# First batch of a state-space and expert block: a third PSUM bank for the states' transposes, C's columns ahead of the D products, an early table load, low halves two states on

### What does this kernel compute?

```python
# state-space layer: z = layernorm(x), input = ctx
x = einsum('ed,bld->bel', in_proj_w, hidden_states)
u = silu(causal_conv4(x, conv_w) + conv_b)
x_dbl = einsum('ke,bel->bkl', x_proj_w, u)           # dt_lo (16 rows), B (16), C (16)
delta = softplus(einsum('er,brl->bel', dt_proj_w, dt_lo) + dt_proj_b)
A = -exp(A_log)
state = state * exp(d_t[..., None] * A) + (d_t * u_t)[..., None] * B_t[:, None, :]
y_t = einsum('ben,bn->be', state, C_t)
y = (y + D * u) * silu(z)
x = x + tanh(g_xattn) * y
# feed-forward layer on layernorm(x)
output = _expert_ffn(x, Ws1, Wsg, Ws2)
for e in range(7):
    output = output + _expert_ffn(x, W1[e], Wg[e], W2[e]) * w_e[..., None]
x = x + tanh(g_ffn) * output
```

### Which lines change?

The states' transposes of the first batch go round three banks, `ps_mid[0]`, `ps_mid[1]` and `ps_y[2]`, which was a bank of `in_proj`; `in_proj` keeps `ps_y[1]` alone once the loop runs. Within a state TensorE now does three transposes, the half product of `in_proj`, the first sum, the fourth transpose and the other three sums. The transposes of C (`ccols`) come before the D products. ScalarE runs a Tanh on one column before it waits for the first data. The low half of a weight piece is made after the scans of the state two after its high half's, not one.

```diff
-        ps_mid = [ctx.enter_context(nc.psum_tensor(f"ps_mid{i}", [P, L], F32)) for i in range(2)]
+        ps_mid = [ctx.enter_context(nc.psum_tensor(f"ps_mid{i}", [P, L], F32)) for i in range(2)] + [ps_y[2]]
...
+        def stage_bank(m, et):
+
+            q = T * (m - 1) + et
+            pair = T + AHEAD
+            return (ps_y[1 + q % 2], q - 2) if q < pair else (ps_y[1], pair - 2 if q == pair else q - 1)
...
+        FIRST_BANKS = [p % 2 for p in range(NFIRST)] + [q % 3 for q in range(T * DS)] + [i % 2 for i in range(T)]
...
-                    bank = ps_y[1 + et % 2]
-                    if T * (m - 1) + et >= 2 and 0 in part:
-                        pe.wait_ge(in_staged, T * (m - 1) + et - 1)
+                    bank, before = stage_bank(m, et)
+                    if before >= 0 and 0 in part:
+                        pe.wait_ge(in_staged, before + 1)
...
-            front(0, "xproj", "dt0", "dt1", "dt2", "dt3")
+            front(0, "xproj", "dt0", "dt1", "dt2", "dt3", "ccols")
             pe.wait_ge(setup_a, 2 + T)
             for i in range(T):
                 first_init(i)
-            front(0, "ccols", "z0")
+            front(0, "z0")
...
             for n in range(DS):
-                state_to_rows(0, n, 0)
-                for i in range(1, T):
-                    state_to_rows(0, n, i)
-                    first_add(n, i - 1)
-                first_add(n, T - 1)
+                if n == 0:
+                    state_to_rows(0, n, 0)
+                    state_to_rows(0, n, 1)
+                    pe.wait_ge(in_staged, T + AHEAD)
+                    state_to_rows(0, n, 2)
+                else:
+                    for i in range(3):
+                        state_to_rows(0, n, i)
                 q = AHEAD + n // 2
                 if q < 2 * T:
                     in_proj(2 + q // T, q % T, (n % 2,))
+                first_add(n, 0)
+                state_to_rows(0, n, 3)
+                for i in range(1, T):
+                    first_add(n, i)
...
+            act.wait_ge(setup_v, 1)
+            act.activation(first_act[:], ones[:], ACT.Tanh)
             act.wait_ge(conv_ld, 16 * NCONV)
...
-                if n <= 3 * T:
-                    first_low((n - 1) // T, (n - 1) % T)
+                if 0 <= n - 2 < 3 * T:
+                    first_low((n - 2) // T, (n - 2) % T)
```

More of the change, by code:

```diff
@@ L116, in gated_block @@
         pause = sb("pause", [P, 1])
+        first_act = sb("first_act", [P, 1])
         rank = sb("rank", [P, T, NE])
@@ L205, in gated_block @@
         first_sum = sem("first_sum")
-        mid_done = [sem(f"mid_done{i}") for i in range(2)]
-        mid_read = [sem(f"mid_read{i}") for i in range(2)]
+        mid_done = [sem(f"mid_done{i}") for i in range(3)]
+        mid_read = [sem(f"mid_read{i}") for i in range(3)]
         split_st = [[sem(f"split{n}_st{j}") for j in range(T)] for n in "1g2"]
@@ L234, in gated_block @@
         FIRST_FRONT = ["xproj", "dt0", "dt1", "dt2", "dt3", "ccols", "z0", "z1", "z2", "z3"]
-        MID_FIRST = len(FIRST_FRONT) + T * DS + T
+        NFIRST = len(FIRST_FRONT)
         MID_TURN = len(FRONT) + T * DS + T + 2
-        assert MID_FIRST % 2 == 0 and MID_TURN % 2 == 0
+        FIRST_BANKS = [p % 2 for p in range(NFIRST)] + [q % 3 for q in range(T * DS)] + [i % 2 for i in range(T)]
+        MID_FIRST = [FIRST_BANKS.count(bank) for bank in range(2)]
+        assert NFIRST % 2 == 0 and MID_TURN % 2 == 0
         def mid(m, place):
-            o = place + (2 if some(m) else 0)
-            before = o // 2 + (MID_FIRST // 2 + MID_TURN // 2 * (m - 1) if some(m) else 0)
-            return o % 2, before
+            if not some(m):
+                bank = FIRST_BANKS[place]
+                return bank, FIRST_BANKS[:place].count(bank)
+            return place % 2, 1 + place // 2 + MID_FIRST[place % 2] + MID_TURN // 2 * (m - 1)
         def taken(m, place):
@@ L250, in mid_router @@
         def mid_router(b, place):
-            return place, MID_FIRST // 2 + MID_TURN // 2 * b
+            return place, MID_FIRST[place] + MID_TURN // 2 * b
         def front_names(m):
@@ L824, in stage @@
             def stage(m, et):
-                bank, q = ps_y[1 + et % 2], T * (m - 1) + et
+                bank, q = stage_bank(m, et)[0], T * (m - 1) + et
                 if q >= 2:
```

### Where does the old version spend its time?

One profiled execution on the slowest core, in us unless ns is written; L12 is line 12 of the kernel. 1 busy time (PEld: TensorE's weight loads), 2 busy tenths in 40 slices (PEclk: granted clock), 3 DMA queues, 4 the chain that ended last, 5 costly groups with the idle time before them and its releaser, 6 DMA issues.

```text
span 1489.9 us, 18123 instructions
## 1 busy us (share of the span) xinstructions
PE 1401.8 (94%) x6290; PEld 1080.6 (73%) x6290; DVE 1053.2 (71%) x1271; ACT 512.3 (34%) x859; POOL 430.7 (29%) x224
## 2 busy tenths in 40 slices
PE   8778889999999989999999979999999999999999
PEld 4444466777777767777778857777777878888887
DVE  6788876898899874689999864689999853222222
ACT  4766635444433323433233123433233111111111
POOL 0000023678777711123232211123233211111111
PEclk8899989999999999999999989999999999999999
DMA  6234414756776664455555554455555554655552
GB/s 207 78 134 148 163 43 147 283 206 236 248 254 227 219 231 130 153 186 177 178 183 174 193 213 129 155 184 178 179 185 174 189 174 161 205 194 193 186 169 84
DMA packets 90797, 266.38 MB, mean 179 GB/s; under 512 B 11472, under 2 KB 11600, under 8 KB 90336
## 3 DMA queue, kind: packets, MB, share of 16 engines
q1 hardware_dynamic: 85472, 258.39, 51.4%
q10 hardware_dynamic: 5248, 6.96, 1.3%
HBM read 207.39 MB, written 57.93 MB: 178 GB/s over the span
## 4 chain that ended last, share of the span: by engine, by line
PE 70%; DVE 18%; issue 5%; ACT 5%; DMA 0%; POOL 0%; ACTq 0%; DVEq 0%; POOLq 0%
PE ps_hg L464 19%; PE ps_h L464 18%; PE ps_y L464 12%; PE ps_y L616 7%; DVE st L1148 7%; PE ps_mid L542 5%; DVE y_rows L1154 3%; PE ps_h L534 2%; ACT dA L807 2%; DVE st L1139 1%; DVE u L1028 1%; PE ps_mid L512 1%; DVE h_tmp L1274 1%; DVE h_tmp L1269 1%; PE ps_mid L508 1%
## 5 line engine op out<-in xcount | busy, mean ns | idle before, releaser
L1425 POOL TENSOR_TENSOR h_lo<-h_tmp,h_hi 128x512 fp32r<-128x512 f32 x128 | 281.1, 2196 | 780.2 <-ACT h_hi L879 780.2
L464 PE MATMUL ps_h<-x_hi,w_split 128*128 128x512 f32 x1024 | 352.7, 406 | 9.6 <-issue 5.3
L464 PE MATMUL ps_hg<-x_hi,wg_split 128*128 128x512 f32 x1024 | 351.3, 404 | 0.0
L1148 DVE TENSOR_TENSOR_SCAN st<-dA,st 128x1024 f32<-128x1024 f32 x128 | 296.6, 2328 | 0.0
L464 PE MATMUL ps_y<-w_split,h_hi 128*128 128x512 f32 x1024 | 256.5, 398 | 1.2 <-ACT h_hi L879 1.2
L464 PEld LDWEIGHTS ps_h<-x_hi,w_split 128*128 128x128 f32 x1024 | 196.2, 192 | 52.0 <-issue 7.5
L879 ACT ACTIVATE h_hi<-h_tmp 128x512 fp32r<-128x512 f32 x128 | 81.0, 632 | 433.2 <-DVE h_tmp L1274 433.2
L464 PEld LDWEIGHTS ps_hg<-x_hi,wg_split 128*128 128x128 f32 x1024 | 196.9, 192 | 41.4 <-issue 0.2
L1269 DVE SCALAR_TENSOR_TENSOR h_tmp<-h_tmp,ps_h 128x512 f32<-128x512 f32 x128 | 87.8, 686 | 185.7 <-ACT h_tmp L873 185.3
L464 PEld LDWEIGHTS ps_y<-w_split,h_hi 128*128 128x128 f32 x1024 | 189.0, 189 | 40.0 <-ACT h_hi L879 2.4
L464 PE MATMUL ps_hg<-x_lo,wg_split 128*128 128x512 f32 x512 | 203.0, 396 | 0.0
(11 more groups left out here) (140 smaller groups left out, 1120.5 us busy)
## 6 DMA issues: line engine op xcount, KB each, us to landing
w_split<-split_scratch SPq DMA_DIRECT2D x192, 512.0 KB, 4.9
wg_split<-split_scratch SPq DMA_DIRECT2D x96, 512.0 KB, 4.3
split_scratch<-w_split SPq DMA_DIRECT2D x64, 512.0 KB, 4.2
b_all<-xd_scratch SPq DMA_DIRECT2D x64, 256.0 KB, 3.9
split_scratch<-wg_split SPq DMA_DIRECT2D x32, 512.0 KB, 3.1
w_raw<-in_W_dram SPq DMA_DIRECT2D x14, 1024.0 KB, 7.9
wg_raw<-in_Wg_dram SPq DMA_DIRECT2D x7, 1024.0 KB, 10.0
dA<-in_x_dram SPq DMA_DIRECT2D x4, 1024.0 KB, 7.6
```

What stands on the lines that cost most here:

```text
L464: mm = pe.matmul(out_, lhs[a], rhs[c], start=first and q == 0, stop=last and q == len(sides) - 1)
L1148: dve.tensor_tensor_scan(flat[1], flat[0], flat[1], 0.0, ALU.mult, ALU.add).then_inc(scan_done, 1)
L1425: pool.tensor_tensor(h_lo[:, j, :], h_tmp[j % 2][:], h_hi[:, j, :].bitcast(F32), ALU.subtract).then_inc(hl_ready, 1)
```

### What were the times without the change?

| what | value |
|---|---|
| median of three runs | 1487.75 us |
| profiled execution, its own time | 1491.74 us |
| its span | 1489.9 us |
| busy, share of the span | PE 94%, DVE 71%, ACT 34%, POOL 29% |
| chain that ended last, by engine | PE 70%, DVE 18%, issue 5%, ACT 5% |
| 100 to 120 us, busy in 20 us | PE 17.10, DVE 15.83, ACT 14.00; granted TensorE clock 0.91 |
| 30 to 40 us, busy in 10 us | PE 10.00, DVE 4.94, ACT 4.10; granted clock 0.67 |
| 220 to 260 us, busy in 40 us | PE 39.78, DVE 26.86, ACT 25.05; granted clock 0.96 |

### Faster or slower?

The edit saved 1.6% of the run time.

The kernel after took 1464.34 us (median of four, 1462.22 to 1466.30), the kernel before 1488.32 us beside it (1487.33 to 1489.44). The ratio is 0.9838, 95% interval 0.9821 to 0.9855: faster by 24.0 us. The profiled execution of after took 1462.22 us with a span of 1460.4 us.

A forecast was written before the change was run, and what follows sets the result against it. The prediction took VectorE's waits for ScalarE's high halves to hold the state loop, and TensorE to bound what follows the first batch. Gains of 16.5 + 5 + 1.2 = 22.7 us from 1487.75 gave 1465 us, range 1460 to 1474.

The forecast's parts named there:

- state loop: First batch's loop over states: VectorE's waits go and it sets the pace; 16 to 17 us gained, 16.5 in the sum.
- C's transposes: Front of the first batch: with C ahead of the D products, ScalarE reads C's columns sooner; 5 us gained.
- table load: Start of the front: ScalarE's 1.28 us load at 8.43 us moves under the input's load; 1.2 us gained.
- the waits before the low halves: State loop: VectorE waits 18.2 us for ScalarE's high halves before twelve low halves; two states on, these are long done.
- a help that would let the new pace hold: State loop: third bank and half product between transposes and sums take out TensorE's waits for ScalarE; no separate gain given.
- The pace: State loop: VectorE, with 7.24 us of own work, sets a pace of 7.3 to 7.5 us a state.
- TensorE's 7.6 us busy a state: State loop, partly at the lower clock: if this becomes the pace, the loop gives 15 us.
- the new bound: Front: with C first, the D products' end, about 1 us later at about 38.2 us, bounds VectorE's start, against 43.19.
- The strongest way to slower: State loop: fourth transpose behind first sum and half product, TensorE at lower clock, passes 8.84 us a state; 1492 us; slower 0.02.
- The stage behind: After the first batch, the first 200 us: bound by TensorE, should only start earlier; no gain of its own.

### Why the time was forecast right and the main cause wrong

The forecast was 1465 us, from a sum of 16.5 (state loop), 5 (C's transposes) and 1.2 us (table load); measured were 1464.34 us, and 19.0, 4.6 and 1.17 us.

The main cause of the measured outcome: TensorE may now transpose three tiles of a state before its first sum, which waits for ScalarE, and a third PSUM bank takes the third of them. With that part of the change alone (third bank and order) the kernel took 1473.46 us against 1490.04 us, 16.6 us; the whole change gave 24.0 us. The stretch from state 1's first scan to the first sum read fell from 126.3 to 109.2 us.

**The step that failed: the waits before the low halves are the cost, and making the low halves two states on removes them.** For a piece of weights ScalarE makes a high half and VectorE, which needs it, the low half. The prediction read 18.2 us of idle time before VectorE's low halves, released by ScalarE's high halves, as the loop's loss. With the low halves moved and nothing else, the kernel took 1488.66 us against 1490.04 us (ratio 0.9993, interval 0.9983 to 1.0002), and 15.9 us of wait stood before the next instruction, for TensorE's transposes. The idle time told how much faster VectorE is than the turn of the two other engines, not what held it. The prediction took the bank and the order for a help that would let the new pace hold; they were the cause, and the low halves added 1.9 us on top of them, about the one wait of 1.79 us left at the first low half. The size came out near because VectorE's own pace, 7.24 us a state, was the floor in either reading, so the right total is no sign of a right cause: the wrong one had the same 18.2 us in it.

How the old turn cost what it did, from the traces. In the kernel before, a pair of states took 16.03 us where the granted clock was 1.00 and 17.68 to 17.72 us where it was 0.90, against 14.48 us of VectorE. So of 3.2 us lost in a pair of the slower kind about 1.55 us were the turn itself: TensorE sums a tile before it transposes the next one, so ScalarE stands 1.14 and 0.61 us a state for the third and the fourth tile, and its decays and high half come between. The other 1.65 us or so were TensorE at its lower level, 1.2 of 2.4 GHz: after it had stood 2.12 us for ScalarE, a tile's sum took 2.07 us instead of 1.02 to 1.13. The stand alone does not decide this: after the same 2.12 us in the next pair the sum took 1.13 us. At full clock the wait before the low half is 1.45 us; six of these are 8.7 of the 18.2 us, so about half of the loss was the turn and about half came where the clock was low (an estimate from these figures). In the kernel after the granted clock is 1.00 from 40 to 160 us. With two banks and only the half product moved into that gap, in one run, the clock was 1.00 from 60 to 160 us too, a pair took 15.5 us and the stretch 115.3 us. With three banks in the old order nothing was won, 127.6 us; with three transposes ahead and the half product left late, all of it, 107.3 us. So the moved half product helps where the old order stays, and is not needed where three transposes go ahead. Whether the new order would do as much with two banks stays open, as no run has it.

Why a pair with two banks and the half product moved still takes 1.0 us more than VectorE's work: the transposes are late by 0.95 us once a pair, the third and fourth still behind the first and second sum. This is read from the timeline; no run takes it apart further.

The Trainium skill, page "Perfetto Trace Analysis", section "Optimizing Tensor Performance", says that independent matmul groups should rotate through different PSUM banks, so that the reading of one overlaps the matmuls of the next. The kernel before rotated through two. The runs agree for a third where the program's order lets the rotation work (109.2 us of stretch with it, 126.3 us before) and show its limit: three banks in the old order gave 127.6 us.

**The pace, forecast at 7.3 to 7.5 us a state.** It was 7.24 us, VectorE's floor. Against the middle of the forecast, 7.4 us, that is 0.16 us a state, 1.9 us for twelve states (an estimate), and so most of the 2.5 us by which the loop gained more than 16.5 us. The caution behind the forecast was TensorE's 7.6 us busy a state; that included work at the lower clock, and at 1.00 its busy time in the kernel after is 12.52 us a pair, 6.3 us a state.

**C's transposes ahead of the D products, forecast 5 us.** Near: 4.6 us. ScalarE read C's columns at 31.19 us instead of 38.22, and VectorE's product of delta and u, which starts the scans, began at 37.39 us instead of 43.19, 5.80 us earlier, of which 1.17 us had come from the table load. The forecast had the end of the D products as the new bound. In the kernel after it was: they ended at 37.30 us (forecast about 38.2 us without the table load's 1.2 us, so about 37.0 us with it). In the runs with the same front but three banks in the old order, two banks, or the half product late, the D products ended at 36.27, 36.80 and 36.25 us, and VectorE began at 36.55, 36.94 and 36.58 us without a wait, so there its own chain was the later one. The D products, like this start, vary from run to run with the granted clock (0.65 to 0.83 from 30 to 40 us): the old front began the product at 41.72 to 43.19 us in three runs, the new one at 36.55 to 37.79 us in five. The gain of the whole front is thus known to about 1 us, on average 5.4 us (an estimate from these runs).

**The table load under the input's load, forecast 1.2 us.** Right: 1.17 us at the first SiLU product, out of a load of 1.28 us. The Trainium skill, page "ScalarE: Activation LUTs", section "What ACT_TABLE_LOAD costs", gives about 1283 ns for the load itself, and the row shows 1.28 us. It adds about 1380 ns of draining for every switch to a different set; the two loads later in the front, before the logarithms and before the exponentials, show none of it: in the kernel after, the second starts at 35.30 us, 0.01 us behind the logarithms, and the exponentials start at 36.60 us, 0.02 us behind the load. The whole front by itself, both parts without the loop's change, gave 4.6 us in one run.

**The strongest way to slower, 1492 us.** It needed TensorE at its lower clock in the loop. The opposite came: the granted clock was 0.85 to 0.91 from 60 to 120 us and from 140 to 160 us in the kernel before, and 1.00 from 40 to 160 us in the kernel after.

**The stage behind was to be only earlier.** The medians differ by 24.0 us, the first batch by 25.5 us in the profiled executions; the interval of the ratio, about 5 us wide, covers that difference, so no effect on the stage behind is shown.

### What carries over to other kernels?

Idle time before an instruction names who released it last, not who sets the pace: when three engines hand work round and none is busy throughout, look whether the waiting engine stands in the chain of waits at all. Here VectorE did not, and letting it ask one state later moved the wait and not the time. A further buffer pays only if the program's order lets the producer fill it before it waits for the consumer, so order and buffer are to be changed together and tested one by one. And a gap of TensorE can cost twice, once as the gap and once where its clock is low behind it.

### What did the runs show of the hardware that was not expected?

In the kernel before TensorE stood 2.12 us for ScalarE six times between 74 and 164 us, with the same instructions around it. Behind four of these stands (those that end at 76.39, 93.97, 111.69 and 145.40 us) sums took up to 2.07 us, and behind two (129.37 and 163.11 us) 1.02 to 1.13 us. So pairs of the same instructions took 17.6 to 17.7 us or 16.0 us, 1.65 us apart. With two banks and the half product of 0.86 us moved into the gap, the stands were 1.24 us or shorter up to 140 us, and the clock was 1.00 from 60 to 160 us; but a stand of 2.59 us at 145.87 us, where no half product was left, was not followed by the lower clock either. What decides between the two levels behind a stand of this length, no run shows.
